# Requesting the two transfers of the last spare tile behind the first and second store of the stream

## What was changed

The two halves of tile 6, the last spare tile, leave the end of the spare loads of the step before (and the end of the loads of step 0). In every step from 1 on they are requested behind the first and the second store.

```diff
-SPARE_HALVES = [(t, k) for t in range(SPARE) for k in range(NK)]
+SPARE_HALVES = [(t, k) for t in range(SPARE - 1) for k in range(NK)]
+HELD_HALVES = [(SPARE - 1, k) for k in range(NK)]
@@ in step(b) of SyncE
                 issued = 0
+                for t, k in HELD_HALVES:
+
+                    store(b.before(), issued)
+                    load(b, t, k)
+                    issued += 1
                 for i, (t, k) in enumerate(LATE_HALVES):
                     due = min(FIRST_STORES + STORES_PER_TILE * i // NK, NEEDED)
                     for n in range(issued, due):
@@
                     store(b.before(), n)
                     if b.number + 1 < B:
-                        t, k = SPARE_HALVES[spare]
-                        if n >= ADDED[TILES - SPARE + t, k] - 1 + STORES_BETWEEN:
+                        t, k = SPARE_HALVES[min(spare, len(SPARE_HALVES) - 1)]
+                        if spare < len(SPARE_HALVES) and n >= ADDED[TILES - SPARE + t, k] - 1 + STORES_BETWEEN:
                             load(b.after(), t, k)
                             spare += 1
```

## What the kernel has to compute

```python
x_proj = einsum('mc,bchw->bmhw', w_in, x)             # 256 channels -> 16 modes
fs = fftshift(fft2(x_proj, norm='ortho'))
mag_avg = abs(fs).mean(axis=1)                        # over the modes
energy = segment_sum(mag_avg * high_mask, bin_idx)    # 180 bins of angle
...                                                   # smoothed; the two highest peaks
gain = where(near_a_peak, 1.2, 1.0); ...              # 0.8 elsewhere at high frequencies
x_enh = ifft2(ifftshift(fs * gain), norm='ortho').real
return x + einsum('cm,bmhw->bchw', w_out, x_enh)
```

## Where the time went without the edit

| | |
|---|---|
| time, median of 3 | 1373.99 us (1373.87 to 1375.19) |
| the profiled execution | 1372.08 us, span 1370.3 us |
| PE busy | 1162.0 us, 85% |
| DVE busy | 924.1 us, 67% |
| ACT busy | 313.3 us, 23% |
| DMA queue 1 (all tiles) | 538.96 MB, 98.9% of 16 engines |
| HBM over the span | 393 GB/s |
| GB/s in slices 1 to 6 of 40 | 356, 406, 253, 416, 403, 412 |
| load of a half tile, issue to landing | 10.4 us, x512 |
| store of a half tile, issue to landing | 9.9 us, x512 |
| load of `mats_sb`, 546.0 KB, the first of the kernel | 3.5 us |
| chain that ended last | PE 42%, DMA 34%, DVE 15%, SPq 4%, issue 3% |

### Profiler output for the unedited kernel

How to read it: one execution, slowest core, us unless ns; L and a number is a source line. 1 busy time by engine, 2 the same in 40 slices (tenths; PEclk the granted TensorE clock), 3 DMA queues, 4 the chain that set the end, 5 groups by cost and what they waited for, 6 DMA issues and landing times.

```text
span 1370.3 us, 34035 instructions
## 1 busy us (share of the span) xinstructions
PE 1162.0 (85%) x14810; PEld 767.5 (56%) x14810; DVE 924.1 (67%) x1525; ACT 313.3 (23%) x865; POOL 0.2 (0%) x4
## 2 busy tenths in 40 slices
PE   7998888988898888888978888888898988888864
PEld 3565655655565554655646556565665656556553
DVE  0476785767758676685667857577576766857677
ACT  2322213122131221313212132221312213222210
POOL 0000000000000000000000000000000000000000
PEclk9999999999999999999999999999999999999998
DMA  9969999999999999999999999999999999999949
GB/s 356 406 253 416 403 412 414 393 410 391 417 413 398 414 391 416 413 400 412 391 410 403 413 411 394 409 402 415 409 397 399 400 416 412 406 413 396 415 180 374
DMA packets 148706, 541.12 MB, mean 395 GB/s; under 512 B 16848, under 2 KB 17232, under 8 KB 148432
## 3 DMA queue, kind: packets, MB, share of 16 engines
q1 hardware_dynamic: 148560, 538.96, 98.9%
HBM read 270.45 MB, written 268.44 MB: 393 GB/s over the span
## 4 chain that ended last, share of the span: by engine, by line
PE 42%; DMA 34%; DVE 15%; SPq 4%; issue 3%; ACT 1%; DVEq 0%
DMA out<-x_slots 21%; PE ps L493 16%; DMA x_slots<-in_x 13%; DVE x_slots L749 10%; PE ps L432 8%; PE ps L474 6%; PE ps L611 4%; PE ps L456 3%; SPq L358 3%; PE ps L450 3%; DVE spectrum L865 2%; PE ps L543 1%; SPq L364 1%; PE ps L570 1%; ACT image L680 1%
## 5 line engine op out<-in xcount | busy, mean ns | idle before, releaser
L749 DVE TENSOR_TENSOR x_slots<-ps,x_slots 128x1024 f32<-128x1024 f32 x512 | 604.0, 1219 | 157.8 <-PE ps L493 157.8
L493 PE MATMUL ps<-room,w_out_sb 32*128 32x256 f32 x4096 | 295.3, 401 | 105.8 <-DVE x_slots L749 104.5
L432 PE MATMUL ps<-x_slots,w_in_sb 128*32 128x256 f32 x4096 | 291.5, 389 | 40.5 <-DMA x_slots<-in_x 37.2
L493 PEld LDWEIGHTS ps<-room,w_out_sb 32*128 32x128 f32 x4096 | 194.2, 185 | 193.3 <-issue 187.9
L640 ACT COPY projected<-ps 128x256 f32<-128x256 f32 x256 | 95.4, 373 | 446.1 <-PE ps L432 446.1
L432 PEld LDWEIGHTS ps<-x_slots,w_in_sb 128*32 128x32 f32 x4096 | 99.2, 109 | 157.5 <-DMA x_slots<-in_x 66.6
L474 PE MATMUL ps<-mats_sb,spectrum 128*128 128x128 f32 x1024 | 146.3, 286 | 4.6 <-DVE spectrum L865 4.6
L742 DVE TENSOR_TENSOR image<-image,ps 128x128 f32<-128x128 f32 x128 | 50.7, 396 | 143.4 <-PE ps L450 143.4
L474 PEld LDWEIGHTS ps<-mats_sb,spectrum 128*128 128x128 f32 x1024 | 126.5, 194 | 32.3 <-issue 23.2
L456 PE MATMUL ps<-mats_sb 128*128 128x256 bf16 x938 | 138.2, 275 | 4.3 <-DMA mats_sb<-in_mats 4.3
L450 PE MATMUL ps<-mats_sb,projected 128*128 128x128 f32 x512 | 112.6, 301 | 18.6 <-ACT projected L640 17.4
(11 more groups left out here) (54 smaller groups left out, 544.7 us busy)
## 6 DMA issues: line engine op xcount, KB each, us to landing
x_slots<-in_x SPq DMA_DIRECT2D x512, 512.0 KB, 10.4
out<-x_slots SPq DMA_DIRECT2D x512, 512.0 KB, 9.9
bin_counts_sb<-in_bin_counts SPq DMA_DIRECT2D x1, 1150.5 KB, 17.1
mats_sb<-in_mats SPq DMA_DIRECT2D x1, 546.0 KB, 3.5
w_out_sb<-in_w_out_t SPq DMA_DIRECT2D x8, 16.0 KB, 10.7
theta_sb<-in_theta SPq DMA_DIRECT2D x1, 65.0 KB, 9.6
reach_sb<-in_reach SPq DMA_DIRECT2D x1, 65.0 KB, 10.2
w_in_sb<-in_w_in_t SPq DMA_DIRECT2D x1, 16.0 KB, 3.2
```

The source lines that it names most:

```text
L432: mm = nc.tensor.matmul(pj[BAND * j:BAND * j + BAND, :], w_in_sb[:, k, :], xs[:, b.slot(t), k, 2 * W * rows:2 * W * rows + 2 * W], start=( ...
L493: mm = nc.tensor.matmul(expanded[n % 3][:, bank, columns], w_out_sb[rows, e, P * k:P * k + P], y_sb[block % 4][rows, :], start=True, stop= ...
L749: nc.vector.tensor_tensor(rows, expanded[n % 3], rows, ALU.add).then_inc(added, 1)
```

## Timing with the edit

Slower: a run takes 1.9% more time than it did.

The changed kernel takes 1400.66 us (median of 4 runs, 1395.71 to 1402.58), the kernel before 1374.59 us beside it; the ratio is 1.0188, 95% interval 1.0173 to 1.0203. It is 26 us slower. The profiled execution has a span of 1400.8 us (1370.3 before).

What follows compares the result with a forecast made beforehand. Transfers were taken to bound the kernel: 0.9 us less a batch gives 13 us over 14 steady batches, against 2.5 us lost once, so 1374 - 13 + 2.5 = 1363.5 us, with a range of 1352 to 1379.

Steps and rivals of the forecast that it cites:

- What bounds the kernel: Whole kernel: transfers bound it, queue 1 busy for 98.9% of the span; what counts is how long the queue runs short.
- The hole that was to be closed: Just after the stream begins, SyncE waiting for store 0 to land: 1.7 us of full rate lost a batch, 1.4 recovered.
- Tile 7's first half: In the stream of each batch: the slot of tile 7 would be freed about 2 us earlier.
- the depth of the backlog: Before store 0: twelve transfers of 1.25 us last 15 us, to 663.4; after the change ten last to 660.9.
- a new gap of about 0.5 us: Before store 0 lands: backlog ends at 660.9, store lands about 662.7 against 662.15 in a gapless queue.
- The rival that I named: Before store 0: shallower backlog, queue dry over 2 us, tiles 7 and 8 pushed back; 1384 us, chance 0.21 for slower.
- The one-time cost: First change of batches, where the queue is idle anyway: moving two loads out costs 2.5 us once.

## Afterwards

### Why the prediction missed

**The main cause.** The changed kernel is slower (1400.7 against 1374.6 us, where 1363.5 was forecast) because the two loads of tile 6 were the work that kept the DMA queue busy until the first store of the stream. Set against 417 GB/s, the bytes moved within 6 us of that store now fall short by 2.92 us a batch in place of 0.15, and closing the hole behind the fourth store gives back only 0.91 us of that. The period of a batch grew by 1.83 us (82.97 to 84.80), which is 24 us over 13 steady batches; the rest came with the first and the last. That the empty stretch is the cause was tested without touching a transfer: with half of the products of the inverse transform left out, which brings the first store nearer to the end of the backlog, the changed kernel fell by 19 us, to 1381.4, and its empty time there from 2.92 to 1.48 us; the same cut in the kernel before gained nothing (1376.2 us). And with one of the two loads put back, the empty time was 1.42 us and the kernel took 1380.2 us.

**What bounds the kernel** was right for the kernel before: it is the transfers. In all eight kernels the period of a batch is 80.8 us of transfers (78.4 with two loads made small) and the time in which bytes fall short. But the forecast left out what bounds the empty part. From the landing of a batch's last tile to the next first store TensorE and VectorE needed at least 29.86 us, in the kernel before as in the changed one, and the queue has to live on the last stores and the spare loads meanwhile.

**The hole that was to be closed**, in which the queue ran short 7 to 9 us behind the first store, was there and did close. I counted 1.7 us of it and took 1.4 as won; the mean was 1.49 us, of which 0.91 went. Tile 7's first half was indeed requested earlier, 4.1 in place of 5.8 us behind the first store, but its second half came at 10.0 in place of 8.5 us (medians), since the store that frees its slot now stands behind the held loads.

**The step that failed is the depth of the backlog.** The forecast counted the transfers requested behind the load of tile 2, from the moment at which it landed ("12 x 1.25 = 15 us, to 663.4"), and found "a new gap of about 0.5 us". By that count the first store, requested 10.75 us behind the landing of tile 2, would find 4.25 us of work in the queue of the kernel before and 1.75 us in the changed one. The trace's record of every transfer has 2.14 and 0.05 us (means of 13 batches). I took all twelve transfers as untouched at the moment at which tile 2 lands. But several are in motion at once: when tile 2 landed, 2.1 us of the transfers behind it had already been moved in the kernel before, and 1.9 us in the changed one. The rows at hand contradicted the count: with the four stores of 1.25 us each behind 663.4, the queue of the kernel before should have held out until 668.4 us, and it was at 147 GB/s from 666.

A second term was put at nothing: the first store came 11.5 us behind the landing of tile 2 in place of 10.9, as the inverse transform now waited for the gains in 13 batches and not in 4. With both, 1.75 - 1.93 - 0.76 (11.51 less 10.75) = -0.9: the queue runs dry 0.9 us ahead of the first store, and 0.89 us are missing there. A third term was not foreseen either: behind the first bytes of that store another 1.24 us are missing, though the DMA share is back at 0.95 and more. On the other side I had allowed 2.25 us (3.5 less 1.25) from the request of the store to its first bytes, and they came after 0.84. If the 2.4 us by which the rows contradict the count (668.4 less 666) are added to the forecast 0.5, the sum is 2.9 too. But that it meets the measured 2.92 is partly luck, as the other terms offset each other.

The Trainium skill, on the page DMA: Bandwidth & Descriptors, section "Anatomy of one DMA — SWDGE (gpsimd) path", puts a fixed cost of about 2.0 us on a transfer, for those that GpSimd issues, most of it the wait for the receipt behind the last byte. The first large load here, 546 KB issued by SyncE in an empty queue, took 3.5 us where the bytes alone take 1.3 at 420 GB/s, so the 2.2 us on top of them are near that figure. Where they lie differs: its first packet started 1.0 us behind the request, and its last one ended 0.4 us ahead of the landing.

**The rival that I named** had the right direction and mechanism (a backlog shallower than counted, 1384 us), but was too small: it took 0.5 us a batch more, and 1.83 was measured. I gave it a chance of 0.21.

**The one-time cost** of two loads moved out of an idle stretch at the first change of batches was put at 2.5 us; the first period grew by 4.0 us (81.4 to 85.4).

**What did not cause it.** TensorE's clock looks guilty: granted 0.965 in place of 0.989, busy time up by 24.0 us, time up by 26. With 16 products more ahead of the projection of tile 12 the clock was 0.989 again, and the kernel took 1398.4 us. The kernel before with the shortened inverse transform had a clock of 0.968 and took 1376.2 us. The slow products stand where TensorE waits for loads anyway. The Trainium skill, on the page TensorE: Matmul & The Clock Gate, section "HAM oscillation — how this bites in real kernels", counts half of the throttled time as lost. The trace has 33 us at the lower level before and 100 us after, so for the added 66 us that would be an estimate of 33 us, and the run in which the low clock was taken away gave back 2.

**What stays open**: why the queue starts unevenly behind the first store (369, then 229 and 131 GB/s, with four transfers requested), which is 1.24 of the 2.92 us, and why the two requests made small still cost 10 us at the new place against the old one (1371.2 and 1361.1 us).

### What to carry to other kernels

A prefetch at the end of a phase is not only work that could be done later: it may be all that keeps a bounding queue busy while the next phase's first request is being computed. Before moving it into a hole, compare it with the computation that it has to cover (at least 29.86 us a batch here), and measure the slack of that backlog by its own end, from the rates just ahead of the first request and just behind it, and not by counting requests behind a landing; check the count against a moment at which the trace shows the queue empty. And weigh each engine's added busy time by whether it waited there for something else.

### What the runs showed of the hardware

The lower clock cost almost nothing here: at a mean granted clock of 0.965 and 0.989 the changed kernel without and with 16 more idle products a batch took 1400.7 and 1398.4 us. When a load of 512 KB landed in the full queue, 2.1 us of the transfers requested behind it had already been moved (mean of 13 batches, at 417 GB/s). The first store of a stream in the changed kernel landed 3.0 us behind its request (median of 13), and in the eight batches in which all 16 DMA engines stood idle before it, the first packet came after 0.84 us. And a transfer in this queue is worth very different amounts by its place: the data of two loads a batch, 33 us of transfer over the kernel, cost 13 us in the backlog (1374.4 against 1361.1) and 29 us behind the first stores (1400.7 against 1371.2).
